# Key parts placed part by part, from tile to row layout, without the scratch in device memory

**Profiler page.** One profiled execution on the slowest core, in us unless ns is written; L12 is line 12 of the kernel. 1 busy time (PEld: TensorE's weight loads), 2 busy tenths in 40 slices (PEclk: granted clock), 3 DMA queues, 4 the chain that ended last, 5 costly groups with the idle time before them and its releaser, 6 DMA issues.

```text
span 637.9 us, 10442 instructions
## 1 busy us (share of the span) xinstructions
PE 496.5 (78%) x3886; PEld 340.2 (53%) x3886; DVE 388.0 (61%) x1179; ACT 258.7 (41%) x532; POOL 131.7 (21%) x147
## 2 busy tenths in 40 slices
PE   0875669879898869947638689899999787778895
PEld 0543346556576646623435466567667465456553
DVE  2369534766567665587976255555555453779873
ACT  2241244666546534424632164355355235212320
POOL 2022110353434551400012012012112000021210
PEclk9986677997868986777978699999899688879997
DMA  6677826455343381040013644653462300000000
GB/s 174 119 205 241 185 67 127 106 118 125 82 97 94 71 172 42 20 97 1 1 42 96 120 106 103 138 128 94 96 132 76 68 2 2 1 7 9 14 16 14
DMA packets 42341, 54.35 MB, mean 85 GB/s; under 512 B 19068, under 2 KB 35260, under 8 KB 40718
## 3 DMA queue, kind: packets, MB, share of 16 engines
q1 hardware_dynamic: 41746, 52.63, 35.8%
q10 hardware_dynamic: 544, 1.05, 0.6%
HBM read 40.53 MB, written 12.95 MB: 84 GB/s over the span
## 4 chain that ended last, share of the span: by engine, by line
PE 43%; DVE 25%; issue 23%; ACT 5%; DMA 2%; POOL 1%; POOLq 0%; SPq 0%; ACTq 0%; DVEq 0%
PE psum L1311 7%; PE psum L1367 4%; PE psum L1540 4%; PE psum L1380 4%; PE psum L1349 4%; DVE arena L939 3%; PE psum L1294 3%; PE psum L1328 3%; PE psum L1557 3%; PE psum L1413 3%; DVE arena L943 3%; DMA arena<-in_ctx_n 2%; DVE arena L912 1%; DVE arena L930 1%; DVE arena L924 1%
## 5 line engine op out<-in xcount | busy, mean ns | idle before, releaser
L703 ACT ACTIVATE arena<-psum 125x448 f32<-125x448 f32 x192 | 94.6, 541 | 74.9 <-PE psum L1367 73.2
L1349 PE MATMUL psum<-arena 99*112 99x375 bf16 (+1 forms) x256 | 93.6, 382 | 31.2 <-issue 19.1
L943 DVE CUSTOM_DVE_ANT_0 arena<-psum,maskqk 112x375 bf16<-112x375 f32 x128 | 68.4, 545 | 51.3 <-issue 50.5
L939 DVE TENSOR_REDUCE arena<-psum 112x1 f32<-112x375 f32 x128 | 66.2, 541 | 45.1 <-PE psum L1349 44.7
L1367 PEld LDWEIGHTS psum<-arena 102*125 102x125 bf16 x768 | 75.1, 157 | 22.9 <-ACT arena L703 10.9
L1367 PE MATMUL psum<-arena 102*125 102x112 bf16 x768 | 77.8, 240 | 8.8 <-ACT arena L703 8.8
L505 POOL TENSOR_TENSOR arena<-arena 128x750 f32<-128x750 f32 (+1 forms) x32 | 34.0, 1064 | 242.4 <-ACT arena L674 242.4
L1349 PEld LDWEIGHTS psum<-arena 99*112 99x112 bf16 (+1 forms) x256 | 35.7, 143 | 63.3 <-issue 33.9
L1380 PE MATMUL psum<-arena 125*32 125x112 f32 x1536 | 64.5, 292 | 0.0
L1311 PE MATMUL psum<-arena,w_k 128*128 128x375 f32 x128 | 60.9, 609 | 1.6 <-DVE arena L912 1.5
L912 DVE SCALAR_TENSOR_TENSOR arena<-psum,b_k,arena 128x375 f32<-128x375 f32 x32 | 19.4, 607 | 61.2 <-PE psum L1311 61.0
(11 more groups left out here) (189 smaller groups left out, 740.6 us busy)
## 6 DMA issues: line engine op xcount, KB each, us to landing
k_scr<-arena SPq DMA_DIRECT2D x48, 187.5 KB, 2.7
arena<-k_scr SPq DMA_DIRECT2D x16, 562.5 KB, 6.3
arena<-k_scr SPq DMA_DIRECT2D x16, 375.0 KB, 7.9
arena<-in_ctx_n SPq DMA_DIRECT2D x8, 375.0 KB
arena<-k_scr SPq DMA_DIRECT2D x16, 187.5 KB, 9.0
arena<-in_ctx_T SPq DMA_DIRECT2D x8, 375.0 KB, 3.9
q_scr<-arena SPq DMA_DIRECT2D x48, 56.0 KB, 2.6
arena<-q_scr SPq DMA_DIRECT2D x16, 168.0 KB, 3.1
```

The source lines that it names most:

```text
L703: act.activation(pr[k % NP], t_bank[k % 2][0:KP, 0:GROUP * SQ], ACT.Exp).then_inc(s["p_ready"], 1)
L939: dve.tensor_reduce(nmax[:, k:k + 1], s_bank[at_bank][0:SQ, 0:SK], AX.X, ALU.max, negate=True).then_inc(s["nmax_ready"], 1)
L943: dve.tensor_tensor_reduce(masked[at_bank], s_bank[at_bank][0:SQ, 0:SK], maskqk[:, :], 1.0, -2 * INF, ALU.add, ALU.max, accum_out=nmax[:, ...
L1349: pe.matmul(s_bank[at % NS][0:SQ, 0:SK], qx[i][0:rows, k, :], kx[i][0:rows, k, :], start=True, stop=True).then_inc(s["s_mm"], 1)
```

**Timings so far.**

| what | value |
| --- | --- |
| time, median of 2 runs | 644.99 us (643.63 to 646.34) |
| the profiled execution, its own time | 639.71 us |
| its span in the trace | 637.9 us |
| PE busy | 496.5 us (78%) |
| DVE busy | 388.0 us (61%) |
| ACT, POOL busy | 258.7 us (41%), 131.7 us (21%) |
| transfers | 42341 packets, 54.35 MB |
| chain that ended last | PE 43%, DVE 25%, issue 23%, ACT 5%, DMA 2% |

**Task.**

```python
q = (xn @ w_q).reshape(B, N1, HEADS, HEAD_DIM).transpose(0, 2, 1, 3)
kv_proj = (kvn @ w_kv).reshape(B, N2, 2, HEADS, HEAD_DIM).transpose(2, 0, 3, 1, 4)
k, v = (kv_proj[0], kv_proj[1])
attn = jnp.einsum('bhqd,bhkd->bhqk', q, k) * SCALE
attn = jnp.where(mask == 0, MASK_FILL, attn)
attn = jax.nn.softmax(attn, axis=-1)
out = jnp.einsum('bhqk,bhkd->bhqd', attn, v)
```

**Modification.** The tensor `k_scr` and its stores and loads are gone. As each part becomes ready, SP sends it from `kparts` straight to every place in `kx` that holds it: the high part to three of the six products, the middle part to two, the low part to one, and each half by itself, since 128 partitions of `kparts` become 8 partitions of `kx` with 16 heads each. That makes 12 transfers a sample of 93.75 KB, in place of 3 stores and 3 loads. The stretch of SP's program is now: queries' stores, queries' loads, fill row, keys. `kh` and `kl` of the next sample now wait for `rows_loaded` of the sample before, where they had waited for `k_stored`.

```diff
-            def store_keys(s, n):
-
-                for part, split in enumerate(("kh_ready", "km_ready", "kl_ready")):
-                    sp.wait_ge(s[split], n + 1)
-                    sp.dma_start(k_scr[n % NBUF, 2 - part].rearrange("(f p) n -> p f n", f=HALF),
-                                 kparts[:, part]).then_inc(s["k_stored"], 16)
-
-            def place_keys(s, n):
-
-                i = n % NBUF
-                sp.wait_ge(s["k_stored"], (n + 1) * 48)
-                for g, run in RUNS:
-                    sp.dma_start(kx[i][HD * g:HD * (g + run)],
-                                 k_scr[i, 3 - run:3].rearrange("p (d h) n -> (p d) h n", d=HD)
-                                 ).then_inc(s["rows_loaded"][i], 16)
+            def place_keys(s, n):
+
+
+                i = n % NBUF
                 for part, split in enumerate(("kh_ready", "km_ready", "kl_ready")):
                     sp.wait_ge(s[split], n + 1)
+                    for term, (_, key_part) in enumerate(SPLIT_TERMS):
+                        for f in range(HALF):
+                            if key_part == part:
+                                row = HD * term + HD // HALF * f
+                                sp.dma_start(kx[i][row:row + HD // HALF],
+                                             kparts[:, part, f]
+                                             ).then_inc(s["rows_loaded"][i], 16)
...
                     store_queries(s, turn + 1)
-                    store_keys(s, turn + 1)
                     place_queries(s, turn + 1)
...
+def rows_placed(l, n):
+
+
+    return (n // NBUF + 1) * 16 * (len(RUNS) + HALF * len(SPLIT_TERMS) + (l == 0))
```

More of the change, by code:

```diff
@@ L141, in build_program @@
         s_bank, t_bank, pv_bank, prep = banks[0:3], banks[3:5], banks[5], banks[6:8]
-        k_scr = nc.dram_tensor("k_scr", [NBUF, 3, D, SK], BF16).ap()
         q_scr = nc.dram_tensor("q_scr", [NBUF, 3, D, SQ], BF16).ap()
@@ L310, in build_program @@
                 "k32_ready", "kh_ready", "kr_ready", "km_ready", "kl_ready", "q_mm", "q32_ready", "qh_ready",
-                "qr_ready", "qm_ready", "ql_ready", "k_stored", "q_stored", "v_mm", "v_ready", "s_mm",
+                "qr_ready", "qm_ready", "ql_ready", "q_stored", "v_mm", "v_ready", "s_mm",
                 "nmax_ready", "nmax_split", "nmT_mm", "nmT_ready", "nmx_loaded", "t_mm", "p_ready", "pv_mm",
@@ L445, in _ @@
             place_fill(s, 0)
-            store_keys(s, 0)
+            place_keys(s, 0)
             store_queries(s, 0)
-            place_keys(s, 0)
             place_queries(s, 0)
@@ L500, in _, with split @@
                                pattern=[[0, GROUP], [-1, 128]], channel_multiplier=1).then_inc(ident_ready, 1)
-            def split(s, n, whole, parts, rest, high, resid, mid, low, stored):
+            def split(l, n, whole, parts, rest, high, resid, mid, low):
+                s = attn[l]
                 pool.wait_ge(s[high], n + 1)
@@ L507, in split @@
                 pool.wait_ge(s[resid], n + 1)
-                if n:
-                    pool.wait_ge(s[stored], n * 48)
+                if n and whole is k32:
+                    pool.wait_ge(s["rows_loaded"][(n - 1) % NBUF], rows_placed(l, n - 1))
+                elif n:
+                    pool.wait_ge(s["q_stored"], n * 48)
                 pool.tensor_tensor(parts[:, 2], rest, parts[:, 1], ALU.subtract).then_inc(s[low], 1)
@@ L523, in prepare @@
                 def prepare(n):
-                    split(s, n, q32, qparts, qr, "qh_ready", "qr_ready", "qm_ready", "ql_ready", "q_stored")
-                    split(s, n, k32, kparts, kr, "kh_ready", "kr_ready", "km_ready", "kl_ready", "k_stored")
+                    split(l, n, q32, qparts, qr, "qh_ready", "qr_ready", "qm_ready", "ql_ready")
+                    split(l, n, k32, kparts, kr, "kh_ready", "kr_ready", "km_ready", "kl_ready")
                 def carry():
@@ L552, in _ @@
                 if l == 0:
-                    split(s, 0, k32, kparts, kr, "kh_ready", "kr_ready", "km_ready", "kl_ready", "k_stored")
-                    split(s, 0, q32, qparts, qr, "qh_ready", "qr_ready", "qm_ready", "ql_ready", "q_stored")
+                    split(0, 0, k32, kparts, kr, "kh_ready", "kr_ready", "km_ready", "kl_ready")
+                    split(0, 0, q32, qparts, qr, "qh_ready", "qr_ready", "qm_ready", "ql_ready")
                     pool.wait_ge(prologue_done, 1)
@@ L565, in _ @@
                     pool.wait_ge(s["kl_ready"], NB)
-                    pool.wait_ge(s["k_stored"], NB * 48)
-                    split(attn[1], 0, k32, kparts, kr, "kh_ready", "kr_ready", "km_ready", "kl_ready", "k_stored")
+                    pool.wait_ge(s["rows_loaded"][(NB - 1) % NBUF], rows_placed(0, NB - 1))
+                    split(1, 0, k32, kparts, kr, "kh_ready", "kr_ready", "km_ready", "kl_ready")
                     pool.wait_ge(s["q_stored"], NB * 48)
-                    split(attn[1], 0, q32, qparts, qr, "qh_ready", "qr_ready", "qm_ready", "ql_ready", "q_stored")
+                    split(1, 0, q32, qparts, qr, "qh_ready", "qr_ready", "qm_ready", "ql_ready")
             def rescale_z(m, first):
@@ L669, in prep_step @@
                     act.wait_ge(s[name + "32_ready"], (n + 1) * halves)
-                    if n:
-                        act.wait_ge(s[name + "_stored"], n * 48)
+                    if kind == "kh" and n:
+                        act.wait_ge(s["rows_loaded"][(n - 1) % NBUF], rows_placed(l, n - 1))
+                    elif kind == "kh" and l:
+                        act.wait_ge(attn[0]["rows_loaded"][(NB - 1) % NBUF], rows_placed(0, NB - 1))
+                    elif n:
+                        act.wait_ge(s["q_stored"], n * 48)
                     elif l:
-                        act.wait_ge(attn[0][name + "_stored"], NB * 48)
+                        act.wait_ge(attn[0]["q_stored"], NB * 48)
                     act.activation(parts[:, 0], src, ACT.Copy).then_inc(s[name + "h_ready"], 1)
@@ L1344, in scores @@
                     if k == 0:
-                        pe.wait_ge(s["rows_loaded"][i], (n // NBUF + 1) * 16 * (2 * len(RUNS) + (l == 0)))
+                        pe.wait_ge(s["rows_loaded"][i], rows_placed(l, n))
                     if at >= NS:
```

**Outcome.** Change in run time: +10.7%.

| what | before | after |
| --- | --- | --- |
| time, median | 642.6 us (10 runs) | 716.2 us (11 runs, 705.94 to 720.64) |
| ratio after to before | | 1.1067 (95% interval 1.1007 to 1.1127) |
| profiled execution | 639.71 us, span 637.9 us | 717.36 us, span 715.5 us |

The change made the kernel 10.7% slower. The ratio leaves out executions over 1.5% above the fastest of their kernel; the profiled one of after is among those left out, so its span grew by more (77.6 us) than the 10.7% say (68.6 us of 642.6).

The account below looks back on a forecast made before the run. TensorE and VectorE set the pace inside a turn; key rows delay only its first score matmul. 10.8 us plus 2 us give about 13, taken as 10 after waits on VectorE: 645 less 10 is 635 us, range 626 to 645.

Parts of the forecast that it names:

- the landing of the last two transfers: After the low part, two transfers of 93.75 KB land in some 3 us, so rows stand 6 to 9 us earlier.
- 10.8 us of gain: Five short waits and the 4.4 us one ahead of a turn's first score matmul (L1349) all go: 10.8 us.
- A smaller term: In SP's queue, twelve issues at about 0.41 us each (1.23 us for three) take some 5 us.
- The other side: 750-byte pieces into eight partitions land in 9 us and queue: 15 turns by 2 us, 675 us; slower, chance 0.10.
- The wait ahead of the first score matmul: TensorE's waits at L1349 are for the key rows; at most 16.9 us are to be had.
- the prediction had counted on 2 us: First long wait, 55 to 90 us: SP issues late behind weight transfers, so only 2 us of 6.1 go.
- 10 us of 645: Whole kernel: about 13 us gained, some returning as waits on VectorE, so 10 us taken off 645.

**Why the prediction was wrong.**

**The main cause.** The kernel got slower because each new transfer writes its 750-byte pieces into eight adjacent partitions, and these transfers move only 53 GB/s, where the loads of before moved 171. The 1.15 MB of a sample's keys take about 22 us, and the first score matmul of the next turn waits for the last of them (82.8 us in 12 waits, 19.1 us in 8 before). With nothing changed but the distance of the eight partitions, twelve apart, the same bytes in the same pieces and the same 12 issues moved at 136 GB/s, one wait of 6.5 us was left, and the kernel took 631.42 us, 1.4% less than the kernel before (ratio 0.9859, 0.9766 to 0.9951).

**The step that failed.** The step is the landing of the last two transfers. The prediction said "If those two land like a store, in some 3 us", and built 10.8 us of gain on it. It took a time to landing from a transfer of another shape: the store writes to device memory, at 36 ns a piece. Pieces of the same size into eight neighbouring partitions take 133 ns. So it treated the last two transfers as if they stood alone, while ten others were queued ahead of them at 1.8 us each (96,000 bytes at 53 GB/s). It priced the latency after the low part and never the throughput of the whole sample. A smaller term was off too: it counted 0.41 us for an issue, some 5 us for twelve, and twelve took 8.22 us.

**The other side was seen and priced too low.** The prediction named the eight partitions and the queueing behind one another as the way to a slower kernel, with 2 us in each of 15 turns, 675 us, and a chance of 0.10. It took 9 us to landing as the bad case; 12 transfers at 1.8 us are 22 us. In layer 1 a turn became 6.7 us longer on average (30.35 against 23.65 us). A part of that it had no term for: after a wait of 6.54 us TensorE ran with a granted clock of 0.50, the level of 1.2 GHz, for 4 us, and four matmuls took 2.51 us there and 1.28 us later in the turn at 1.00. Its busy time grew by 16.3 us in all; no run shows how much of that is the clock.

**What was right.** The wait ahead of the first score matmul was indeed for the key rows, and sending parts as they come does take it off when the transfers are quick: with the rows twelve apart, of the eight waits of before (19.1 us) only the first was left, 6.5 us in place of 6.1, of which the prediction had counted on 2 us. With 32 adjacent partitions of four heads for each transfer the kernel took 630.87 us, a ratio of 0.9864 (0.9792 to 0.9936) to the kernel before: 1.4%, where the prediction had 10 us of 645, or 1.6%. So the gain was there, and the shape of the destination turned it into a loss over seven times as large (10.7%). In both of these runs the keys lie in other rows than the scores need: they show what the transfers cost, not a finished kernel. A score is a sum over the rows, so with the rows twelve apart the queries would have to be placed in the same order; what that costs no run shows.

**What was no cause.** Twelve issues a sample take SP 8.2 us, and did so at 631 us too. That eight rows keep only about eight pieces under way cost nothing measurable here either: with often 16 or 17 under way (32 adjacent partitions) the kernel took 630.87 us, with eight (rows twelve apart) 631.42 us. In both, SP's issues set the rate, at some 140 GB/s.

**How the rate goes with the rows.** Counted in groups of four neighbouring partitions, eight adjacent rows reach two groups and moved 53 GB/s; eight rows two apart and 16 adjacent rows reach four and moved 86 and 93; rows twelve apart and 32 adjacent rows reach eight and moved 136 and 145, with SP's issues as the limit. The Trainium skill, page "SBUF — State Buffer", section "Door 1: The DMA port swizzle", states that the transfer rate goes by how many of 16 ports the partitions reach, and that four neighbouring partitions share one. By that rule these layouts reach two, four and eight ports, and the runs agree in order. An estimate from its 435 GB/s for 16 ports gives 54 for two, which the trace meets with 53, and 109 for four, which the runs do not reach with 86 and 93. Rows of 12,000 bytes from device memory went into eight adjacent partitions at 78 GB/s, above that estimate; there the measurement stands, and no run explains it. The Trainium skill, page "DMA: Bandwidth & Descriptors", section "Why a DMA increments its semaphore by 16 and not by 1", states that a transfer runs on the largest number of engines, up to 16, that divides the outermost size of both sides. For eight rows that is eight, and the 9.4 and 7.5 pieces under way on average are near it.

**What stays open.** When the loads from device memory were cut to eight adjacent rows each, the old kernel rose to 765.61 us, so transfers of eight rows cost there too. But these rows of 12,000 bytes passed at 78 GB/s, more than the 53 of the small pieces into the same partitions, and each took 1.28 us against 1.12 before, with some eight under way in place of 16: there the halved number of rows under way explains most of the loss. No run separates the source from the size of the piece.

**What to carry to other kernels.**

Price a transfer by its throughput as well as its latency: bytes of the whole batch over the rate that its destination allows, queued in order, and only then the landing of the last one. A change of layout that writes few neighbouring partitions can be much slower than the detour that it replaces (53 against 171 GB/s here), so order the layout such that each transfer reaches rows far apart, or many rows. When a wait recurs once a turn, ask what limits the length of the loop after the change: here it became high key part, 22 us of transfer, first score matmul, and 6 us later the next high key part.

**What was unexpected of the hardware.**

- The same eight rows' worth of pieces moved at 53, 86 and 136 GB/s with the rows adjacent, two apart and twelve apart, and 32 adjacent rows at 145: in these layouts the rate went with the number of groups of four partitions that a transfer reaches.
- More engines did not help where the rows were the limit: 16 adjacent rows had twice the pieces under way of eight rows two apart, each took some 150 ns in place of 80, and the rates were 93 and 86 GB/s.
- A tile-to-tile issue of this shape costs SP about 0.68 us (12 in 8.22 us, waits for the parts included, and 8.23 us where the pieces moved at 136 GB/s), the loads of key rows 0.41 us (three in 1.23 us), so that with the rows far apart the issues set the rate at some 140 GB/s.
